# GpSimd's subtractions for expert 0 cut into seven pieces inside the second attention's loop

### Which function is being tuned?

```python
content_logits = jnp.einsum('bhid,bhjd->bhij', q + rel_content_bias, k)
pos_logits = relative_shift(jnp.einsum('bhid,hjd->bhij', q + rel_pos_bias, pos_k))
attn = jax.nn.softmax(content_logits + pos_logits, axis=-1)
out = jnp.einsum('bhij,bhjd->bhid', attn, v)
...
for e in range(E):
    h = jax.nn.relu(xr @ w1[e].T + b1[e])
    y = h @ w2[e].T + b2[e]
    out = out + tok_w[:, e:e + 1] * y
```

### What does the change do?

Ahead of the loop GpSimd no longer subtracts expert 0's low parts. It makes the features' low parts for three pairs of heads (two before), and VectorE for one (two before). Within the loop, after the normalisations of each of the first seven steps, GpSimd subtracts 384 columns of expert 0's low parts. The sum of the first attention's result and the output bias (`x1b`), which stood ahead of the loop, and the clearing of expert 1's rows come behind it. The counts of the semaphores follow.

```diff
+        PIECE = 384
+        FIRST_LOWS = [(a, "w1_lo" if a < W_DOWN else "w2_loP") for a in range(0, W_ALL, PIECE)]
+        FIRST_W1, FIRST_W2 = W_DOWN // PIECE, (W_ALL - W_DOWN) // PIECE
...
-            split_first(0)
-            pool.wait_ge(S["x1_done"], TT)
-            bout = rows[:, R_BOUT:R_BOUT + CH].unsqueeze(1).broadcast_to([128, TT, CH])
-            pool.tensor_tensor(x1b[:, :, :], x1[:, :, :], bout, ALU.add).then_inc(S["x1b_done"], 1)
-
-            for r in range(2):
+            zero_low(0)
+            for r in range(3):
                 pool.wait_ge(S["rfhi_done"], r + 1)
                 h = slice(2 * r, 2 * r + 2)
                 pool.tensor_tensor(rf_lo[:, :, h, :], rfeat[:, :, h, :], rf_hi[:, :, h, :].bitcast(fp32), ALU.subtract).then_inc(S["rflo_done"], 1)
...
                     pool.tensor_scalar(p1(s)[:, j, :], p1(s)[:, j, :], rrec1[:, b:b + 1], 1.0, ALU.mult, ALU.mult).then_inc(S["pn1_done"], 1)
+                if s < len(FIRST_LOWS):
+                    a, done = FIRST_LOWS[s]
+                    if s == 0:
+                        pool.wait_ge(S["w1_hi"], 1)
+                        pool.wait_ge(S["w2_hi"], 1)
+                    if W_B <= a < W_DOWN:
+                        pool.wait_ge(S["pn1_done"], 2 * (s + 1))
+                    if a == W_DOWN:
+                        pool.wait_ge(S["w1_lo"], FIRST_W1)
+                    low_part(0, a, a + PIECE, REST if W_B <= a < W_DOWN else 128, done)
+            pool.wait_ge(S["x1_done"], TT)
+            bout = rows[:, R_BOUT:R_BOUT + CH].unsqueeze(1).broadcast_to([128, TT, CH])
+            pool.tensor_tensor(x1b[:, :, :], x1[:, :, :], bout, ALU.add).then_inc(S["x1b_done"], 1)
             pool.wait_ge(S["score1_done"], NB // 2 + 1)
             pool.wait_ge(S["pn1_done"], NB - 1)
-            split_first(1)
+            pool.wait_ge(S["x1b_done"], 1)
+            zero_low(1)
+            split_w1(1)
...
-            for r in range(2, HEADS1 // 2):
+            for r in range(3, HEADS1 // 2):
                 dve.wait_ge(S["rfhi_done"], r + 1)
...
-                        pe.wait_ge(S["rflo_done"], 2)
-                        pe.wait_ge(S["rfeat_done"], HEADS1 + 2)
+                        pe.wait_ge(S["rflo_done"], 3)
+                        pe.wait_ge(S["rfeat_done"], HEADS1 + 1)
```

More of the change, by code:

```diff
@@ L270, in _ @@
                 if e >= 2:
-                    sp.wait_ge(S["w1_lo"], 2 * (e - 1))
+                    sp.wait_ge(S["w1_lo"], FIRST_W1 + 2 * (e - 2))
                 sp.dma_start(wraw[:, e % 2, 0:W_DOWN], wexp_d[e][:, 0:W_DOWN]).then_inc(ld_w[e % 2], 16)
                 if e in (2, 3):
-                    sp.wait_ge(S["w2_loP"], e - 1)
+                    sp.wait_ge(S["w2_loP"], FIRST_W2 + e - 2)
                 if e >= 4:
@@ L382, in _ @@
                     pool.tensor_scalar(p1(s)[:, j, :], p1(s)[:, j, :], rrec1[:, b:b + 1], 1.0, ALU.mult, ALU.mult).then_inc(S["pn1_done"], 1)
+                if s < len(FIRST_LOWS):
[11 more added lines that the diff above has]
+            pool.tensor_tensor(x1b[:, :, :], x1[:, :, :], bout, ALU.add).then_inc(S["x1b_done"], 1)
             pool.wait_ge(S["score1_done"], NB // 2 + 1)
             pool.wait_ge(S["pn1_done"], NB - 1)
-            split_first(1)
+            pool.wait_ge(S["x1b_done"], 1)
+            zero_low(1)
+            split_w1(1)
+            pool.wait_ge(S["o1_ps"], HEADS1 // 2)
+            pool.wait_ge(S["w1_lo"], FIRST_W1 + 2)
+            pool.memset(xB_bias[REST:128, :].bitcast(fp32), 1.0).then_inc(S["ones_set"], 1)
+            pool.wait_ge(S["ones_set"], 1)
+            pool.wait_ge(S["w2_hi"], 2)
+            low_part(1, W_DOWN, W_ALL, 128, "w2_loP")
             pool.wait_ge(S["tokw_done"], 1)
@@ L1292, in up @@
                 pe.wait_ge(S["w1_hi"], e + 1)
-                pe.wait_ge(S["w1_lo"], 2 * (e + 1))
+                pe.wait_ge(S["w1_lo"], FIRST_W1 + 2 * e)
                 pe.wait_ge(bias_rows[e % 2], 32 * (e // 2 + 1))
@@ L1320, in down @@
                 if e < 2:
-                    pe.wait_ge(S["w2_loP"], e + 1)
+                    pe.wait_ge(S["w2_loP"], FIRST_W2 + e)
                 else:
```

### What does the profiler show before the change?

How to read it: one execution, slowest core, us unless ns; L and a number is a source line. 1 busy time by engine, 2 the same in 40 slices (tenths; PEclk the granted TensorE clock), 3 DMA queues, 4 the chain that set the end, 5 groups by cost and what they waited for, 6 DMA issues and landing times.

```text
span 166.8 us, 2896 instructions
## 1 busy us (share of the span) xinstructions
PE 157.2 (94%) x995; PEld 136.0 (81%) x995; DVE 116.1 (70%) x291; ACT 92.1 (55%) x217; POOL 89.0 (53%) x113
## 2 busy tenths in 40 slices
PE   7699999999999978997999999998999999999992
PEld 5378476578787766885998897998899999999992
DVE  0638699698979846596587635385499797976752
ACT  3123607689696882590898635286256675653500
POOL 8499964578386502991556493008926448091000
PEclk9999999999999999999999999999999999999999
DMA  5950042216600000630000270026528748500001
GB/s 157 309 183 0 2 141 62 75 56 154 273 4 0 0 0 0 190 147 0 0 2 4 41 290 0 4 49 284 189 46 285 194 156 271 182 13 0 4 0 47
DMA packets 6404, 15.91 MB, mean 95 GB/s; under 512 B 1358, under 2 KB 3702, under 8 KB 6390
## 3 DMA queue, kind: packets, MB, share of 16 engines
q1 hardware_dynamic: 6102, 15.27, 28.8%
q10 hardware_dynamic: 288, 0.45, 0.8%
HBM read 14.72 MB, written 0.96 MB: 94 GB/s over the span
## 4 chain that ended last, share of the span: by engine, by line
PE 80%; POOL 8%; DMA 3%; DVE 3%; ACT 2%; issue 2%; ACTq 0%; POOLq 0%; DVEq 0%
PE bank L1310 18%; PE bank L1334 11%; PE bank L1335 5%; PE bank L1000 5%; PE bank L968 5%; PE bank L1088 4%; PE bank L1197 4%; POOL wsplit L348 4%; DMA cols<-in_cols 3%; PE bank L1061 3%; PE bank L1076 3%; PE bank L1230 2%; PE bank L1204 2%; POOL tapw L305 2%; PE bank L1024 2%; POOL wsplit L376 2%
## 5 line engine op out<-in xcount | busy, mean ns | idle before, releaser
L348 POOL TENSOR_TENSOR wsplit<-wraw,wsplit 128x768 fp32r<-128x768 f32 (+2 forms) x18 | 35.3, 1983 | 37.0 <-ACT wsplit L423 16.9
L1310 PE MATMUL bank<-xparts,wsplit 128*128 128x256 f32 x240 | 31.0, 285 | 1.0 <-issue 0.9
L1310 PEld LDWEIGHTS bank<-xparts,wsplit 128*128 128x128 f32 x240 | 29.4, 191 | 1.7 <-ACT wsplit L423 1.2
L1334 PE MATMUL bank<-wsplit,parts 128*128 128x384 f32 x96 | 27.7, 358 | 0.0
L423 ACT ACTIVATE wsplit<-wraw 128x1536 fp32r<-128x1536 f32 (+1 forms) x16 | 21.1, 1329 | 9.9 <-PE bank L1335 7.4
L335 POOL TENSOR_TENSOR attn<-relt 128x256 f32<-128x256 f32 x24 | 18.8, 807 | 11.2 <-DVE nmax L738 7.5
L1335 PE MATMUL bank<-wsplit,parts 128*128 128x192 f32 x96 | 24.0, 250 | 0.0
L597 ACT ACTIVATE parts<-bank 128x512 fp32r<-128x512 f32 x24 | 14.3, 598 | 13.6 <-PE bank L1310 13.4
L1335 PEld LDWEIGHTS bank<-wsplit,parts 128*128 128x128 f32 x96 | 18.3, 191 | 0.0
L891 DVE SCALAR_TENSOR_TENSOR parts<-bank,parts 128x512 fp32r<-128x512 f32 x24 | 15.5, 681 | 4.0 <-ACT parts L597 4.0
L1334 PEld LDWEIGHTS bank<-wsplit,parts 128*128 128x128 f32 x96 | 18.1, 188 | 0.0
(11 more groups left out here) (191 smaller groups left out, 304.4 us busy)
## 6 DMA issues: line engine op xcount, KB each, us to landing
wraw<-in_wexp SPq DMA_DIRECT2D x8, 768.0 KB, 4.7
wraw<-in_wexp SPq DMA_DIRECT2D x8, 576.0 KB, 4.8
cst<-in_cst SPq DMA_DIRECT2D x1, 544.0 KB, 7.1
rel_products<-ubuf SPq DMA_DIRECT2D x2, 248.0 KB, 2.0
wqkv<-in_wqkv SPq DMA_DIRECT2D x1, 432.0 KB, 5.5
cst<-in_cst ACTq DMA_DIRECT2D x1, 376.5 KB, 4.3
w1cat<-in_w1cat SPq DMA_DIRECT2D x1, 336.0 KB, 6.3
wqkv<-in_wp SPq DMA_DIRECT2D x3, 96.0 KB
```

Source lines behind the costliest of these rows:

```text
L348: pool.tensor_tensor(w[:, 1, a:b], wraw[0:p, e % 2, a:b], w[:, 0, a:b].bitcast(fp32), ALU.subtract).then_inc(S[done], 1)
L1310: last = mm(halves(UP_BANK[u % 4], TOK)[:, i, :], wt, x[:, :], start=(n == 0), stop=(n == len(terms) - 1))
L1334: mm(y, h_hi[:, e % 2, hh, t], w[:, :, c], start=(hh == 0), stop=False)
```

### How fast was the old version?

| | |
|---|---|
| time, median of 3 runs | 168.52 us (168.41 to 168.76) |
| time of the profiled execution | 168.67 us |
| its span | 166.8 us |
| PE, DVE, ACT, POOL busy | 94%, 70%, 55%, 53% |
| granted TensorE clock | full |
| chain that ended last | PE 80%, POOL 8%, DMA 3%, DVE 3%, ACT 2% |
| chain: four transposes of a step (L1222) | 0.44 us |
| chain: the loop's first and later steps on PE | 1.33 and 1.78 us |
| last single normalisation on POOL ends | 91.32 us |

### What happened to the run time?

Slower: a run takes 2.3% more time than it did.

The changed kernel takes 173.26 us (median; 171.83 to 175.45) against 168.64 for the one before in the same comparison: a ratio of 1.0226, 95% interval 1.0165 to 1.0286. It is slower in both. The ratio leaves out executions that took over 1.5% longer than the fastest of the same kernel (here the one of 175.45 us) and is not the quotient of the two medians.

What follows compares the result with a forecast made beforehand. GpSimd was taken to pace the loop, then TensorE to set the end: scores 0.6 us earlier, loop end near 93.4 instead of 91.3, values 1.5 us later, giving 170.0 us, 8 times in 10 between 169.2 and 171.0.

Steps and rivals of the forecast that it cites:

- GpSimd's step became longer than TensorE's: In the loop: GpSimd's step about 1.85 to 1.9 us against TensorE's 1.33, then 1.78; GpSimd the pace from the first step.
- The step that failed: From the values' product on: TensorE sets the end to the last expert, and little can take the 1.5 us delay back.
- A step was put at 1.85 to 1.9 us: GpSimd's loop step: a pair of normalisations, 0.93 us, plus 384 columns, about 0.9 us, on 64 partitions no less.
- 13.6 was forecast: Loop on GpSimd: from 79.8, seven steps and the last single normalisation, half of 0.93 us, end near 93.4.
- the two terms named for that, 0.44 and 0.58: After the last normalisation: four transposes of 0.44 us and two ScalarE copies of 0.29 us each, before the values' product.
- not 1.5: End of the loop: the values' product, at 93.22 before, starts near 94.7, 1.5 us later.
- The price of a piece: In the loop: 384 columns cost about 0.9 us, from three instructions of 1.77, 1.77 and 2.63 us for 768, 768, 1152.
- The gain at the start: Ahead of the scores: GpSimd's three pairs from 71.05, 1.46 us each, end near 75.5; scores start about 0.6 us earlier.
- VectorE's single pair: Ahead of the scores: VectorE has one pair of heads left, about 73.6 to 75.15.
- TensorE carries the delay to the end: After the loop: from the values' product TensorE sets the end to the last expert; little can take the delay back.

Runs made afterwards that it cites:

- second comparison: The changed kernel, code unchanged, run once more on the same chip as the one with TensorE's waits filled: 172.52 us, ratio 1.0156 (1.0089 to 1.0222).

### Why the prediction missed, and where it was right

**The main cause of the loss was the one forecast: GpSimd's step became longer than TensorE's.** With 384 columns subtracted between the normalisations GpSimd had no gap left and took 1.94 us a step, where TensorE needs 1.33 and later 1.78; TensorE's last three sets of transposes waited 2.30 us for it in all. From the first feature product to the first product of the values it took 19.72 us instead of 16.99. These 2.73 us, less 0.66 gained at the start, are the largest part of the 4.4 us by which the profile of the change is longer. With the pieces cut to 8 columns, all else of the change kept, it took 17.03 us and the kernel stood at 0.9968 (0.9933 to 1.0004) of the time before, against 1.0226 (1.0165 to 1.0286) for the change. With pieces of 192 columns it took 17.20 us: the cost goes by GpSimd's step against TensorE's, not by the columns.

**The step that failed: from the values on, the sum went by the full clock and put a fall at nothing.** The forecast let TensorE set the end from there with no further loss, at the clock that the kernel before showed throughout. In the first profile of the change the granted clock was 0.57 and 0.58 from 122 to 126 us, and twenty products of expert 2's hidden layer took 4.16 us instead of 2.66: 1.50 us more. It is no fixed price of the change: with the same code and nearly the same pauses of TensorE another profile kept the full clock there (2.65 us for the twenty), and in that second comparison the kernel stood at 1.0156 (1.0089 to 1.0222). What lets the clock fall in one execution and not in the next stays open. With products that nobody reads put into TensorE's waits the kernel stood at 1.0140 and 1.0120 in two comparisons, with no clock below 0.997, but the second interval (1.0069 to 1.0171) overlaps that of the change beside it. The Trainium skill, "TensorE: Matmul & The Clock Gate", section "What's actually happening", has the clock gated by how busy TensorE has been of late; the traces show its two levels, but TensorE was busy 3.10 us of 4.00 ahead of the fall, and 3.11 of 4.00 where no fall came, in the kernel before too.

**A smaller miss: three of GpSimd's steps and the end of the loop.** A step was put at 1.85 to 1.9 us, on 64 partitions as on 128, and four of the seven took 1.88 or 1.89. The two pieces on 64 partitions also had to wait for the normalisations in front of them, so these steps took 2.01 and 1.99 us. The last took 2.03: its pair of normalisations took 1.07 us instead of 0.93, next to VectorE's own last normalisation. In a profile in which that one was held up until the loop's end, the step took 1.87. The seven steps with the last normalisation came to 14.04 us (80.56 to 94.60) where 13.6 was forecast. The transposes and copies behind it took 1.45 us where 1.3 was put, and the two terms named for that, 0.44 and 0.58, add up to 1.02 only. Together 0.6 us: the values start 2.07 us later than before, less the 0.76 us by which this profile was late ahead of the change, and not 1.5. The price of a piece was also low, 0.9 us for 384 columns as a share of longer instructions: it took 1.00, one of 192 took 0.59 and one of 8 took 0.20, so a part of each is paid per instruction.

**The gain at the start was right.** It was forecast that VectorE, with two pairs of heads, and not GpSimd was the last that the scores waited for, and that three pairs on GpSimd from the first high part on would start them 0.6 us earlier. Less the 0.76 us they started 0.66 us earlier. VectorE's single pair was said to take about 1.55 us and took 0.77; it was not the last.

**That TensorE carries the delay to the end was right at full clock.** From the first product of the values to the end of the span it took 73.58 us before, 73.61 in the changed kernel's second profile and 73.59 with TensorE's waits filled, where the values started 1.89 us later than before and the span was 1.9 us longer.

The range of 169.2 to 171.0 did not hold 173.26. With the loop's 0.6 us alone 170.0 becomes 170.6, still inside; the 1.5 us of the clock on top give 172.1, and the 0.76 us by which the profile was late 172.9, where that execution took 173.00. So the clock is not all of it: one of the first four executions took 173.52 us at a clock of 0.998. The second comparison, in which five of the changed kernel's six executions had clocks of 0.997 to 1.0, gives 1.0156 x 168.52 = 171.1 us, just above the range.

### What carries over to other kernels?

An idle share of an engine inside a loop is a length per step: 0.85 us of gap in steps of 1.78 us (less in the steps of 1.33) held a piece of 0.59 us and not one of 1.00. Fit the piece to that gap, with the instruction's fixed part in it (what it overran in the few shorter steps was made up later, and the loop took 17.20 us), and look at who else waits for the engine when the rest is put elsewhere. Work moved behind the loop met the second layer norm, and the kernel got no faster by it (1.0295, 1.0236 to 1.0354, against 1.0226, 1.0165 to 1.0286).

### What did the hardware show that was not expected?

A VectorE `tensor_scalar` from SBUF to SBUF can stay blocked for as long as GpSimd has no gap. VectorE's last normalisation of the loop took 0.35 us before the change and 1.03 with it. In one profile of the change with products that nobody reads put into TensorE's waits (timelines of GpSimd, VectorE and TensorE, 90 to 95 us):

```profile
90.47 0.99 POOL L351 TENSOR_TENSOR wsplit<-wraw,wsplit 128x384 fp32r<-128x384 f32 x1
91.45 0.92 POOL L368 TENSOR_SCALAR p<-p,rrec 128x256 f32<-128x256 f32 x2
92.35 0.99 POOL L351 TENSOR_TENSOR wsplit<-wraw,wsplit 128x384 fp32r<-128x384 f32 x1
93.32 0.47 POOL L368 TENSOR_SCALAR attn<-attn,rrec 128x256 f32<-128x256 f32 x1
93.77 0.98 POOL L381 TENSOR_TENSOR xb<-x,rows 128x384 f32<-128x384 f32 x1
94.89 0.73 POOL L346 MEMSET wsplit<- 64x768 f32 x1
...
90.73 4.17 DVE L871 TENSOR_SCALAR attn<-attn,rrec 128x256 f32<-128x256 f32 x1
...
94.96 0.44 PE L1229 MATMUL bank<-cst,attn 128*128 128x128 f32 x2 [0.67 <-DVE attn L871]
```

It took 4.17 us and ended at 94.90, with GpSimd's first pause (94.75 to 94.89), and TensorE waited 0.67 us for it; the values' product there came 96.14 - 75.72 = 20.42 us after the first feature product, 0.75 later than in the other profile of that kernel. With the seven pieces moved behind the loop the two instructions of the second layer norm took 4.79 us instead of 0.67, until GpSimd's three subtractions were over (106.34 and 106.46 us). The Trainium skill, "SBUF — State Buffer", section "Who interferes with whom", says that the two engines share a port pair, that the one that issues first has it for its whole instruction, and that the other fully blocks; it counts `tensor_scalar` among the VectorE instructions that can take the pair. The traces agree that VectorE blocks; the block lasted over several GpSimd instructions in these two profiles and over one in the first profile of the change. What decides between the two stays open.
